# A selective scan regrouped: 4 states x 32 channels in a group, with dt and dt*u spread by DMA

**Profiler page.** One profiled execution on the slowest core, in us unless ns is written; L12 is line 12 of the kernel. 1 busy time (PEld: TensorE's weight loads), 2 busy tenths in 40 slices (PEclk: granted clock), 3 DMA queues, 4 the chain that ended last, 5 costly groups with the idle time before them and its releaser, 6 DMA issues.

```text
span 4797.6 us, 69755 instructions
## 1 busy us (share of the span) xinstructions
PE 4237.6 (88%) x21206; PEld 1777.2 (37%) x21206; DVE 3946.8 (82%) x5617; ACT 3314.4 (69%) x5382; POOL 3935.2 (82%) x5162
## 2 busy tenths in 40 slices
PE   3677888999999999999989999999999999888887
PEld 1333333333333333333333333333333333333332
DVE  2388888888988888888898989898888888898782
ACT  1455566777777777777767777777777777776675
POOL 1378788889888888898988888889898888898872
PEclk9798999999999999999999999999999999999898
DMA  3457655666656565666666656566656655554430
GB/s 80 107 132 164 150 137 131 141 138 138 143 134 141 138 136 135 140 139 136 141 137 140 146 131 143 132 146 139 141 135 141 140 139 138 134 119 118 98 74 5
DMA packets 255529, 623.06 MB, mean 130 GB/s; under 512 B 105268, under 2 KB 170676, under 8 KB 255028
## 3 DMA queue, kind: packets, MB, share of 16 engines
q1 hardware_dynamic: 255156, 618.60, 56.3%
HBM read 540.85 MB, written 77.65 MB: 129 GB/s over the span
## 4 chain that ended last, share of the span: by engine, by line
PE 37%; POOL 23%; DVE 15%; issue 11%; DMA 8%; ACT 5%; SPq 0%; DVEq 0%; POOLq 0%; ACTq 0%
PE ps L678 9%; POOL hc L1159 8%; PE ps L742 6%; DVE hs L1013 5%; DMA dtb<-dt_scratch 5%; DVE ps L1003 4%; PE ps L691 3%; PE ps L802 3%; PE ps L719 3%; DVE tmpd L1073 2%; ACT hg L892 2%; POOL h L1199 2%; PE ps L813 2%; POOL sp L1172 2%; POOL yw L1259 2%
## 5 line engine op out<-in xcount | busy, mean ns | idle before, releaser
L1159 POOL TENSOR_TENSOR hc<-hs,cb 128x448 f32<-128x448 f32 x1792 | 2026.0, 1137 | 443.9 <-DVE hs L1013 240.7
L1013 DVE TENSOR_TENSOR_SCAN hs<-dtb,state,ps 128x448 f32<-128x448 f32 x1536 | 1754.1, 1142 | 85.6 <-issue 1.1
L1003 DVE TENSOR_TENSOR ps<-ps,bb 128x448 f32<-128x448 f32 x1792 | 1098.4, 613 | 464.3 <-PE ps L678 462.6
L850 ACT ACTIVATE dtb<-dtb,decay 128x448 f32<-128x448 f32 x1792 | 1092.0, 658 | 153.1 <-DMA dtb<-dt_scratch 151.1
L678 PE MATMUL ps<-dux,pick 128*128 128x448 bf16 x3584 | 1036.9, 371 | 114.2 <-DVE hs L1013 102.4
L892 ACT ACTIVATE hg<-ps,be 128x448 f32<-128x448 f32 x896 | 524.1, 631 | 416.5 <-PE ps L742 416.2
L678 PE MATMUL ps<-duz,pick 128*128 128x448 bf16 x1792 | 643.1, 359 | 0.0
L678 PEld LDWEIGHTS ps<-dux,pick 128*128 128x128 bf16 x3584 | 282.7, 100 | 812.9 <-issue 444.1
L742 PE MATMUL ps<-xn,we 64*128 64x448 f32 x1792 | 575.5, 595 | 8.6 <-ACT hg L892 5.4
L881 ACT ACTIVATE rz<-ps,bnb 128x448 f32<-128x448 f32 x448 | 281.4, 628 | 258.5 <-PE ps L726 258.1
L691 PE MATMUL ps<-hc,gather 128*32 128x448 f32 x3584 | 444.7, 565 | 0.0
(11 more groups left out here) (171 smaller groups left out, 6260.3 us busy)
## 6 DMA issues: line engine op xcount, KB each, us to landing
dtb<-dt_scratch SPq DMA_DIRECT2D x448, 896.0 KB, 6.7
slab<-h_scratch SPq DMA_DIRECT2D x168, 290.0 KB, 8.2
dt_scratch<-sp SPq DMA_DIRECT2D x112, 224.0 KB, 1.9
h_scratch<-h2p SPq DMA_DIRECT2D x168, 112.0 KB
h<-h_scratch SPq DMA_DIRECT2D x56, 336.0 KB, 4.3
h_scratch<-h1s SPq DMA_DIRECT2D x56, 232.0 KB, 2.2
xw<-xn_scratch SPq DMA_DIRECT2D x112, 112.8 KB, 2.8
xw<-xn_scratch SPq DMA_DIRECT2D x112, 112.5 KB, 3.9
```

Of the source, the lines that this page charges most:

```text
L850: A.activation(a, a, ACT.Exp, scale=decay[k % 2][:, i:i + 1]).then_inc(a_ok, 1)
L1003: V.tensor_tensor(bank, bank, bb[:, k % 2, :], ALU.mult).then_inc(bu_ok, 1)
L1013: V.tensor_tensor_scan(rev(hs[:, n % RH, :], d), rev(dtb[i // 4][:, i % 4, :], d), rev(bank, d), state[:, d, i:i + 1] if k % STEPS >= 2 el ...
L1159: P_.tensor_tensor(hc[:, n % 8, :], hs[:, n % RH, :], cb[:, k % 2, :], ALU.mult).then_inc(hc_ok, 1)
```

**Old kernel.**

| what | before |
|---|---|
| timed runs | 4794.87, 4798.21, 4802.72 us (median 4798.21) |
| profiled execution, its span | 4797.6 us |
| TensorE matmuls busy | 4237.6 us (88%) |
| VectorE busy | 3946.8 us (82%) |
| GpSimd busy | 3935.2 us (82%) |
| ScalarE busy | 3314.4 us (69%) |
| mean granted TensorE clock | 0.962 of full speed |
| DMA moved | 623.06 MB, mean 130 GB/s |

**Computes.**

```python
xs = silu(causal_conv(x @ in_proj_x) + conv_b)          # 128 channels
dbc = xs @ x_proj_w.T
dt = softplus(dbc[..., :16] @ dt_proj_w.T + dt_proj_b)  # tokens x 128
Bm, Cm = dbc[..., 16:32], dbc[..., 32:48]               # tokens x 16 states
dA = exp(dt[..., None] * -exp(A_log))                   # tokens x 128 x 16
dBu = dt[..., None] * Bm[:, :, None, :] * xs[..., None]
h[t] = dA[t] * h[t - 1] + dBu[t]                        # the scan, per channel and state
y = einsum('blds,bls->bld', h, Cm) + xs * D
out = (y * silu(z)) @ out_proj_w.T
...
```

**Modification.** A group becomes 4 states x 32 channels. dt and dt*u of a step are written to DRAM and spread over the partitions by one DMA each, and the picks go. B of four states is spread by one float32 matmul for four groups (a quad) into one PSUM bank; the product by B takes two groups at once, reading dt*u from SBUF and B from PSUM. The exponential writes to a ring of its own. The product by C takes four groups at once, in place, with C copied from PSUM once a quad (before, B and C were copied once a step). The last states of four groups are kept by one copy. The tables of slots are set anew, and a few small results of VectorE go to PSUM.

```diff
+BB_AT, CC_AT, GATHER_AT = 0, 0, 8
...
+                def spread_dt(kk):
                     sp_.wait_ge(dt_out, 16 * (kk + 1))
+                    after(a_ok, DS * (kk - 1))
+                    src = dt_dram[kk % 2].rearrange("(c j) n -> c (j n)", j=QUAD)
+                    sp_.dma_start(dt4[:, kk % 2].rearrange("p j n -> p (j n)"),
+                                  src.unsqueeze(1).to_broadcast([32, QUAD, QUAD * CH])).then_inc(dt_in[kk % 2], 16)
...
-                def pick_du(n):
...
-                    for a in range(3):
-                        part = duz[:, k % 2, :] if a == 2 else top(dux[:, k % 2, a, :])
-                        last = MM(ps[BU[n % 3]][:, 0:CH], pick[:, i, :], part, start=(a == 0), stop=(a == 2))
-                    last.then_inc(bu_ps, 1)
+                def spread_b(b):
+                    k, g = b // QUAD, b % QUAD
+                    pe.wait_ge(m_act, by_act("x", k))
+                    after(bu_ok, 2 * b)
+                    MM(ps[BB][:, 0:CH], wbc[k % 2][:, g, :], u[:, k % 2, :], start=True, stop=True).then_inc(bb_ps, 1)
...
                 def dA(n):
-                    a = dtb[i // 4][:, i % 4, :]
-                    A.activation(a, a, ACT.Exp, scale=decay[k % 2][:, i:i + 1]).then_inc(a_ok, 1)
+                    after(h_ok, n - RA + 1)
+                    A.activation(da[:, n % RA, :], dt4[:, k % 2, i % QUAD, :], ACT.Exp,
+                                 scale=decay[k % 2][:, i:i + 1]).then_inc(a_ok, 1)
...
                 def weigh_b(n):
-                    bank = ps[BU[n % 3]][:, 0:CH]
-                    dve.wait_ge(bu_ps, n + 1)
-                    V.tensor_tensor(bank, bank, bb[:, k % 2, :], ALU.mult).then_inc(bu_ok, 1)
+                    dve.wait_ge(bb_ps, b + 1)
+                    after(h_ok, n)
+                    j = i % QUAD
+                    V.tensor_tensor(bu[:, :, 0:CH], du4[:, k % 2, j:j + 2, :],
+                                    ps[BB][:, 0:CH].unsqueeze(1).to_broadcast([128, 2, CH]), ALU.mult).then_inc(bu_ok, 1)
...
                 for n in SLOTS:
+                    if 0 <= n < END and n % 2 == 0:
+                        weigh_b(n)
                     if 0 <= n < END:
                         scan(n)
-                    if 0 <= n + 1 < END:
-                        weigh_b(n + 1)
...
-                    P_.tensor_tensor(hc[:, n % 8, :], hs[:, n % RH, :], cb[:, k % 2, :], ALU.mult).then_inc(hc_ok, 1)
+                def by_c(b):
+                    quad = hs[:, b % RQ, :, :]
+                    pool.wait_ge(m_act, by_act("cc", b))
+                    pool.wait_ge(st_ok, b + 1)
+                    P_.tensor_tensor(quad, quad, cb[:, b % RC, :].unsqueeze(1).to_broadcast([128, QUAD, CH]), ALU.mult)\
+                        .then_inc(hc_ok, 1)
...
-                def part(kk, a):
...
-                        P_.tensor_tensor(out, x[:, a - 1, :], top(x[:, a - 1, :]), ALU.subtract).then_inc(dx_ok, 1)
+                def product(kk):
+                    P_.tensor_tensor(du[:, :], sp[:, 1, :], u[:, kk % 2, :], ALU.mult).then_inc(du_ok, 1)
```

More of the change, by code:

```diff
@@ L45 @@
 ORDER = [4 * p + 2 * (i % 2) + i // 2 for p in range(EX // 2) for i in range(4)]
-RH = 6
-AHEAD = 6
+RQ = 3
+RA = 6
+RC = 3
+AHEAD = 4
+QUAD = 4
 A_ORD = (0, 6, 1, 5, 2, 4, 3)
@@ L64 @@
[L64 to L70, removed]
@@ L71 @@
-E_AT = {'mean': 1, 'square': 2, 'var': 2, 'power': 4, 'normed': 4, 'tokens_T': 9, 'logits': 10, 'compare': 12, 'places': 13, 'lead': 13, 'ask': 16, 'weigh': 19, 'share': 19, 'weights': 21, 'weight_parts': 21, 'parts': 25, 'fold': 49, 'out': 53}
-E_LAST = {'mean': 1, 'square': 2, 'var': 2, 'power': 4, 'normed': 4, 'tokens_T': 9, 'logits': 10, 'compare': 12, 'places': 13, 'lead': 13, 'ask': 16, 'weigh': 19, 'share': 19, 'weights': 21, 'weight_parts': 21, 'parts': 25, 'fold': 49, 'out': 53}
+STEP_AT = {'fetch_xw': -25, 'x': -19, 'silu_u': -19, 'dt': -18, 'soft_in': -18, 'z': -6, 'soft_le': -16,
+           'soft_ym': -14, 'soft_log': -14, 'soft_dt': -13, 'product': -10, 'put_dt': -8, 'spread_dt': -6,
+           'put_du': -8, 'spread_du': -2, 'skip': 8, 'gate': 21, 'out_proj': 23, 'add_out': 22}
@@ new lines @@
+BB_AT, CC_AT, GATHER_AT = 0, 0, 8
+UP_AT = (0, 0, 1, 1, 2, 2, 3, 3, 8, 8, 9, 9, 10, 11, 11, 13)
+DOWN_AT = (3, 6, 12, 16)
+PAIR_AT = (3, 4, 11, 12)
+THIRD_AT = (0, 0, 1, 1, 3, 4, 5, 5, 6, 6, 7, 8, 10, 10, 11, 11)
+FOLD_AT = (3, 5, 6, 8, 11, 11, 14, 14, 14)
+A_AT = {'cut': -16, 'second': -13, 'put0': -10, 'rem1': -10, 'split1': -9, 'put1': -10, 'rem2': -9,
+        'split2': -7, 'put2': -10, 'arrange': -2, 'x_in': 11, 'paths': 14, 'mean': 14, 'square': 17, 'var': 17,
+        'power': 16, 'scaled': 20, 'normed': 21, 'norm_T': 25, 'keep_xn': 26}
@@ new lines @@
+F_AT = {'fetch': -2, 'x_T': 3, 'paths_in': 5, 'rows': 7}
+A_FIRST = {'cut': -24, 'second': -20, 'put0': -18, 'rem1': -18, 'split1': -16, 'put1': -12, 'rem2': -14,
+           'split2': -11, 'put2': -7, 'arrange': -3, 'x_in': 6, 'paths': 14, 'mean': 14, 'square': 21, 'var': 21,
+           'power': 22, 'scaled': 26, 'normed': 29, 'norm_T': 32, 'keep_xn': 32}
+E_AT = {'mean': 1, 'square': 2, 'var': 3, 'power': 4, 'normed': 4, 'tokens_T': 10, 'logits': 10, 'compare': 12,
+        'places': 15, 'lead': 13, 'ask': 16, 'weigh': 19, 'share': 21, 'weights': 21, 'weight_parts': 22,
+        'parts': 26, 'fold': 49, 'out': 55}
@@ L73 @@
+E_LAST = {'mean': 0, 'square': 2, 'var': 3, 'power': 4, 'normed': 4, 'tokens_T': 9, 'logits': 10, 'compare': 12,
+          'places': 13, 'lead': 14, 'ask': 16, 'weigh': 19, 'share': 21, 'weights': 21, 'weight_parts': 22,
+          'parts': 26, 'fold': 49, 'out': 55}
 EXPERTS = 24
@@ L101, in build @@
         rank8 = sb("rank8", [TT, EX])
-        first = sb("first", [TT, EX, EX])
-        pick = sb("pick", [128, DS, 128], BF16)
-        gather = sb("gather", [128, 56])
+        gather = sb("gather", [128, 32])
         half_pow = sb("half_pow", [128, 82])
@@ L118, in build @@
         wdt = [sb(f"wdt{d}", [DI, DI]) for d in range(2)]
-        wbb = [sb(f"wbb{d}", [DI, 128]) for d in range(2)]
-        wcc = [sb(f"wcc{d}", [DI, 128]) for d in range(2)]
+        wbc = [sb(f"wbc{d}", [DI, 2 * QUAD, 128]) for d in range(2)]
         skip = [sb(f"skip{d}", [DI, 128]) for d in range(2)]
@@ L142, in build @@
         sp = sb("sp", [128, 3, CH])
[L143 to L149, removed]
+        du = sb("du", [128, CH])
+        dt4 = sb("dt4", [128, 2, QUAD, CH])
+        du4 = sb("du4", [128, 2, QUAD, CH])
+        da = sb("da", [128, RA, CH])
+        cb = sb("cb", [128, RC, CH])
+        hs = sb("hs", [128, RQ, QUAD, CH])
         state = sb("state", [128, 2, DS])
@@ L194, in build @@
         w3c = early[:, 1344:1344 + C]
-        rows = [early[:, 1408 + 128 * d:1536 + 128 * d] for d in range(2)]
-        wbc = [early[:, 1664 + 2 * DS * d:1664 + 2 * DS * d + 2 * DS] for d in range(2)]
+        alog = [early[:, 1408 + 76 * d:1484 + 76 * d] for d in range(2)]
+        lane_q = early[:, 1560:1564]
+        masked = early[:, 1564:1628]
+        wbn = [early[:, 1628 + 2 * DS * d:1628 + 2 * DS * (d + 1)] for d in range(2)]
         bnv = early[:, 1728:1810]
-        masked = dtb[0][:, 0, 0:128]
-        early2 = hc[:, :, :].rearrange("p a b -> p (a b)").bitcast(BF16)
+        early2 = da[:, 1:3, :].rearrange("p a b -> p (a b)").bitcast(BF16)
         w3p = early2[:, 0:3 * C].rearrange("p (a b) -> p a b", a=3)
         w3x = early2[0:96, 3 * C:(3 + ZT) * C].rearrange("p (a b) -> p a b", a=ZT)
[L202 to L206, removed]
+        zero = da[:, 0, :]
+        bu = ctx.enter_context(nc.psum_tensor("bu", [128, 2, 512], F32))
+        ps = [ctx.enter_context(nc.psum_tensor(f"ps{i}", [128, 512], F32)) for i in range(6)]
+        BB, YB, MB, AB, RB = 0, 1, 2, 3, (4, 5)
+        first = bu[0:TT, 0, CH:CH + EX * EX].rearrange("p (a b) -> p a b", b=EX)
+        sums = [bu[0:TT, 1, CH + KT * i:CH + KT * (i + 1)] for i in range(2)]
+        one_more = bu[0:TT, 1, CH + 2 * KT:CH + 3 * KT]
+        place = bu[0:TT, 1, CH + 4 * KT:CH + 4 * KT + KT * EX].rearrange("p (k e) -> p k e", e=EX)
         dt_dram = nc.dram_tensor("dt_scratch", (2, 128, CH), F32, kind="Internal").ap()
+        du_dram = nc.dram_tensor("du_scratch", (2, 128, CH), F32, kind="Internal").ap()
         xn_dram = nc.dram_tensor("xn_scratch", (2, 128, TOK + 6), F32, kind="Internal").ap()
@@ L290, in _ @@
                 then(V.tensor_copy(identb[:, :], ident[:, :]))
[L291 to L294, removed]
                 for d in range(2):
[L296 to L300, removed]
+                    then(V.tensor_copy(wbc[d][:, :, :].rearrange("p g (c q) -> p g c q", q=QUAD),
+                                       wbn[d].rearrange("p (g q) -> p g q", q=QUAD).unsqueeze(2)
+                                       .to_broadcast([DI, 2 * QUAD, 32, QUAD])))
                     then(V.tensor_copy(wz[d][:, :].rearrange("p (q r) -> p q r", q=4),
@@ L312, in _ @@
```

(121 more changed lines are left out.)

85 lines of the change are left out of this document (30 added, 55 removed).

**Effect.** Change in run time: +6.4%.

The changed kernel takes 5101.05 us (median of 4; 5100.23 to 5102.47) where the kernel before takes 4798.99: a ratio of 1.064, 95% interval 1.062 to 1.066. It is slower by 302 us; 4430 us had been forecast.

A forecast was written before the change was run, and what follows sets the result against it. VectorE was to bound through its scans: 4798 less 130 of busy time less 464 of waits for picks is 4205 us, plus 225 of waits for B gives 4430 us, range 4310 to 4620.

The forecast's parts named there:

- the stated way to the other side: B's one PSUM bank: TensorE 1.5 us late every quad, VectorE loses 670 us, about 4880 us; chance of slower 0.10.
- the product by B would cost VectorE 970 us: On VectorE, 896 products of double width at 1.08 us each: 970 us against 1098, 130 saved.
- a quad of the product by C on GpSimd: On GpSimd, 4.0 us for a quad, so 1790 us against 2026; two remainder passes of 104 us also go.
- ScalarE would gain two copies a step and stay below VectorE: On ScalarE, two more copies each step, with its load still below VectorE's; no time was given for them.
- half a matmul of wait on each quad for B: At B's one PSUM bank, VectorE waits 0.5 us on each of 448 quads, 225 us together.
- TensorE falls by about 1000 us and no longer bounds: On TensorE, picks removed and float32 matmuls added leave about 1000 us less work, so VectorE bounds through its scans.
- 1680 us of picks: On TensorE, the pick matmuls the change takes away, summed as 1037 + 643 us.
- 672 of float32 matmuls: On TensorE, six added float32 matmuls a step at 1.0 us each, 672 us.

**Why the prediction was wrong.**

The forecast was 4430 us (4310 to 4620), measured were 5101; even the stated way to the other side, 4880 us, fell short.

- That the product by B would cost VectorE 970 us was right: 976. So was a quad of the product by C on GpSimd, 4.0 us forecast and 3.99 measured, with 3491 us of GpSimd's time where 3935 had been. VectorE's busy time was to be 3818 us and is 3757.
- That ScalarE would gain two copies a step and stay below VectorE was wrong: the new slots also part functions of one table, 777 table loads for 449, 421 us, and ScalarE is busy for 3855 us against VectorE's 3757. Yet with the two table entries at fault put back, and the loads at 449, the kernel took 5051 us: this miss is worth 50 us.
- That half a matmul of wait on each quad for B, 225 us, would be the price of the one PSUM bank was wrong in size: VectorE waits 711 us for it. But with B made once a step and used for all its groups that wait fell to 28 us and the kernel took 5194 us: the wait moved to other matmuls of TensorE.
- **The step that failed is "TensorE falls by about 1000 us and no longer bounds".** It took 1680 us of picks off TensorE, added 672 of float32 matmuls, and left the rest at its old price. TensorE's busy time went from 4237.6 to 4217.0 us. Two things took the 1000 us away. The first is the 1680 us: they are two rows of the kernel before added up, 1037 and 643, but these matmuls overlap each other and their neighbours. Together they cover 1369 us, and for only 1017 of these no other matmul runs. With the clock up again (0.971, with useless matmuls added) the changed kernel's own matmuls cover 3754 us, where those of the kernel before without the picks cover 3220: the new float32 matmuls add some 534. So the fall was worth some 480 us at the old clock. The second is the clock: at 0.882 the same matmuls cover 4217 us, 463 more. (These sums are worked out from the traces.)

The main cause of the 302 us is that TensorE did not get lighter, as the lower clock took back what the picks had given, and that it waits more: it is busy for 21 us less than before and idle for 322 us more (882 for 560). ScalarE releases it after 570 us of this idle time, after 152 before, GELUs after 155 for 65. The mean granted clock is 0.882 where it was 0.962: TensorE is at the lower of its two levels, 1.2 GHz for 2.4, for 1206 us where it had been for 368. There its matmuls take up to twice as long: 24 of the second convolution 4.71 us, where the kernel before mostly took 2.46, eight down matmuls 3.25 for 1.72. All that stands behind them, the B of the next quad among it, comes late, and VectorE is idle for 1342 us (5099.2 less 3757.0) where it had been for 851. TensorE's share of the chain that ended last went from 37 to 42% and ScalarE's from 5 to 31%; with the table loads back at 449, TensorE's was 52% and ScalarE's 19.

The Trainium skill, "TensorE: Matmul & The Clock Gate", section "What's actually happening", says that "the default state is throttled, and activity releases the throttle"; the trace agrees in part, with 0.50 granted from 2637 to 2651 us, right after waits, and 1.00 in the kernel before from 2600 to 2690, but in those 14 us TensorE is listed as busy nearly all the time and the clock stayed down.

That the missing matmuls brought the clock down shows in dead work. With 24 useless bf16 matmuls a step added to TensorE the clock came back to 0.948 and the kernel took 5055 us, 46 less by the medians and 35 by the ratios. With 48, as many as the picks had been, the clock was 0.971, above that of the kernel before, and the kernel took 5329 us. At no lower a clock and with as many bf16 matmuls as before, the regrouped kernel is thus some 530 us slower than the kernel before; TensorE is busy for 503 us more there and idle for about as long (590 and 560 us). The float32 matmuls for B and C make most of that: 876 us by their rows, which overlap a little, against 223 for the former two a step. So TensorE's work, in order, sets the time there. The regrouping traded some 1017 us of picks for some 534 of these, and the clock took the gain back. Taking the dead work's 16% of the chain off that run (5331 less 853) gives some 4480 us, close to the forecast; that is an estimate of what the change might bring at best at a held clock, since other work would come into the chain in its place, and no run had it.

The clock is not all of it. The first burst of the expert layer takes 18.0 us every two steps where it took 8.6; with 48 useless matmuls a step it still takes 15.8, with none of it at the lower clock, and the useless matmuls in it can be some 2.5 of that (an estimate from the 987 us by which all of them lengthen TensorE's busy time).

It was not the new slots: with the old ones the regrouped kernel took 5260 us, with the same low clock (0.879) spread over other slots. Nor was it the decay ring: eight for six gave 5093 us. It stays open how the loss divides between the clock and TensorE's waits on ScalarE: that each feeds the other is argued and not shown, and no run held the clock up without added work.

**What to carry to other kernels.**

Before taking matmuls off a TensorE that is over 90% busy, look at what then stands between its waits: its clock may fall, and the remaining matmuls cost more than their old rows say; sum the change at both levels of the clock. Do not add up rows of matmuls that overlap: what leaves with them is the time in which no other matmul runs, here 1017 us of 1680. Where one engine runs a list in order with others, the time saved in one place shows up only if no stretch of the list gets denser than the others can follow, so compare the time per stretch of the program and not averages. And a wait that grew can be a place and not a cause: taking away the longest one (711 us) made this kernel slower.

**What the runs showed of the hardware.**

A scan that reads both inputs from SBUF takes 1875 ns in the mean, 1138 with one of them in PSUM. With both in SBUF, the scans that ran with no GpSimd instruction beside them took 1140 ns, and those that had one 2193; with one input in PSUM GpSimd made no difference. One of GpSimd's products on SBUF rose from 1138 to 1897 ns, while its product by C, four times as wide, stayed at 4.0 us. A comparison whose table went from SBUF to PSUM fell from 2134 to 394 ns, but that pair does not show the same: in the kernel before GpSimd was at work for 85% of its time, in the changed kernel no GpSimd instruction ran beside it. Before, then after:

```profile
L1073 DVE TENSOR_TENSOR tmpd<-tmpd,first 112x256 f32<-112x256 f32 x56 | 119.5, 2134 | 3.1 <-POOL tmpd L1233 3.0
```

```profile
L1083 DVE TENSOR_TENSOR tmpd<-tmpd,bu 112x256 f32<-112x256 f32 x56 | 22.1, 394 | 0.0
```

The Trainium skill, "SBUF — State Buffer", section "Who interferes with whom", says that a VectorE instruction with two SBUF inputs contends with a GpSimd instruction that reads SBUF, and one with a single SBUF input does not; the scans agree, and the comparison is no test of it.
